# One core, three filter layers: the convolution's channel sums taken from its input, the second layer started at tile 14 while the convolution still runs

### What does this kernel compute?

```python
def ddf(x):                                    # three of these, each with weights of its own
    sf = norm_over_taps(einsum('bchw,kc->bkhw', x, Ws) + bs)
    h  = relu(x.mean(axis=(2, 3)) @ W1.T + b1) # the mean of the whole image
    cf = norm_over_taps(h @ W2.T + b2) * std
    return sum(patch[t] * cf[t] * sf[t] for t in range(9))

y = x + conv3x3(leaky(ddf1(x)), Wc) + bc       # layer 1, with a dense 3x3 convolution behind it
out = y + ddf3(relu(ddf2(y)))                  # layers 2 and 3
```

### Which lines change?

The sums of the convolution's output are no longer taken from the output. They are worked out from its input: the leaky step keeps a sum per tile, ScalarE sums the first and last column of each tile (`columns`), the first and last row and the four corners are kept once, and a small matrix, made once at the start from the convolution's weights and layer 2's first channel weights (`bmat`), turns the ten sums into what the mean gave. Layer 2 goes over its tiles in the order 14 to 23, then 0 to 13, and follows layer 1 without a break; the last three groups of the convolution run in its first three tiles, whose products GpSimd and VectorE add up as in layer 1, without PSUM. The first of them takes its taps in another order: seven products are formed with the spatial filter alone, the channel filters are worked out before tap 1, and ScalarE (`scale_products`) and VectorE multiply the seven by them afterwards. The wait of layer 3's products for the place of an addition is worked out by a general function (`freed`), which leaves out the addition of the residual.

```diff
-ADDS = tuple(len(a) for a in ADDED)
+START = 14
+EARLY = 3
+SPLIT = (1, 0)
+SPLIT_ORDER = (0, 2, 4, 5, 6, 7, 8, 1, 3)
...
+        def place(ddf, i):
+            return (i + START) % TILES if ddf == 1 else i
+        def alone(ddf, i):
+            return ddf == 0 or (ddf == 1 and i < EARLY)
+        def order(ddf, i):
+            return SPLIT_ORDER if (ddf, i) == SPLIT else range(TAPS)
+        def adds(ddf, i):
+            return ADDED[0] if alone(ddf, i) else ADDED[ddf]
...
+                    if own and k == 0:
...
+                    if (ddf, i) == SPLIT and k:
+                        pool.wait_ge(scaled, im * (len(ADDED[0]) - 1) + k)
+                    nc.gpsimd.tensor_tensor(out=total, in0=total, in1=prod[:, (SLOTS_0 if own else SLOTS)[tap], :],
                                             op=ALU.add).then_inc(sum_step, 1)
...
+                if alone(ddf, i):
+                    act.wait_ge(sum_step, added(im, ddf, i + 1))
+                else:
+                    act.wait_ge(acc_ready, im * (2 * TILES - EARLY) + (ddf - 1) * TILES + i + 1 - EARLY)
                 if ddf == 1:
-                    nc.scalar.activation(rows(img_b, i * ROWS + 1, ROWS, 1), psum_rows(acc), ACT.Relu,
+                    nc.scalar.activation(rows(img_b, place(1, i) * ROWS + 1, ROWS, 1),
+                                         flat(prod[:, par, :]) if alone(ddf, i) else psum_rows(acc), ACT.Relu,
                                          accum_out=sums[:, ds(i, 1)]).then_inc(tile_done, 1)
...
+            def scale_products(im):
+                act.wait_ge(cf_step, (im * DDFS + 1) * CF_STEPS + 8)
+                for tap in ADDED[0][1:]:
+                    slot = prod[:, SLOTS_0[tap], :]
+                    act.wait_ge(product_ready, (im * PER_IMAGE + TILES) * TAPS + SPLIT_ORDER.index(tap) + 1 + PRIMED)
+                    nc.scalar.activation(slot, slot, ACT.Copy, scale=cf[:, 1, tap:tap + 1]).then_inc(scaled, 1)
+            def columns(im, i, par):
...
+                for side in range(2):
+                    op = nc.scalar.activation(junk[:, par, side, :].unsqueeze(2),
+                                              tile[:, :, side * (W - 1):side * (W - 1) + 1], ACT.Copy,
+                                              accum_out=stats[:, 1 + side, i:i + 1])
+                op.then_inc(columns_done, 1)
...
+                if (ddf, i) == SPLIT:
+                    columns(im, TILES - 1, 1)
                 if ahead(ddf, i, 2, more):
                     round_middle(m + 2)
+                if (ddf, i) == SPLIT:
+                    deviation(im, 1)
+                    scale_products(im)
+                if ddf == 0 and i > 0:
+                    columns(im, i - 1, 1 - par)
...
-                    if ddf == 1:
-                        square(base, ddf)
-                        invert(base)
-                        round_high(base)
-                        round_middle(base)
-                        round_low(base)
-                        square(base + 1, ddf)
-                        deviation(im, ddf)
-                        first_parts(base + 1, ddf)
...
             def mean(im, ddf):
                 done, count = ((x_summed, im * PIECES + PIECES),
-                               (conv_stored, (im + 1) * GROUPS + PRIMED),
+                               (columns_done, (im + 1) * TILES + PRIMED),
                                (tile_done, finished(im, 2)))[ddf]
                 dve.wait_ge(done, count)
-                nc.vector.tensor_reduce(pooled[:], (x_sums[:], y_sums[:], sums[:])[ddf],
+                nc.vector.tensor_reduce((edges[:, 9:10], edges[:, 0:3], pooled[:])[ddf],
+                                        (x_sums[:], stats[:], sums[:])[ddf],
                                         AX_X, ALU.add).then_inc(pooled_ready, 1)
             def channel_weigh(im, ddf):
                 dve.wait_ge(pooled_ready, im * DDFS + ddf + 1)
-                nc.vector.tensor_scalar(weighted[:], w1[:, ddf, :], pooled[:, 0:1], None,
+                if ddf == 1:
+                    nc.vector.tensor_tensor(out=terms[:], in0=bmat[:],
+                                            in1=edges[:].unsqueeze(2).to_broadcast([P, STATS, HID]),
+                                            op=ALU.mult).then_inc(weigh_step, 1)
+                    dve.wait_ge(weigh_step, im + 1)
+                    nc.vector.tensor_reduce(weighted[:], terms[:].rearrange("p j m -> p m j"), AX_X,
+                                            ALU.add).then_inc(cf_step, 1)
+                    return
+                nc.vector.tensor_scalar(weighted[:], w1[:, ddf, :], (edges[:, 9:10], None, pooled[:, 0:1])[ddf], None,
                                         ALU.mult).then_inc(cf_step, 1)
...
                 def leaky(i, par):
-                    dve.wait_ge(sum_step, added(im, 0, i) + ADDS[0])
+                    dve.wait_ge(sum_step, added(im, 0, i + 1))
+                    dve.wait_ge(columns_done, im * TILES + i - 1 + PRIMED)
...
                     nc.vector.scalar_tensor_tensor(out=result[:, par, :], in0=prod[:, par, :],
                                                    scalar=SLOPE, in1=prod[:, par, :], op0=ALU.mult,
-                                                   op1=ALU.max).then_inc(leaky_done, 1)
+                                                   op1=ALU.max, accum_out=stats[:, 0, i:i + 1]).then_inc(leaky_done, 1)
...
+                        for y, part in places:
                             op = nc.vector.scalar_tensor_tensor(out=y, in0=part, scalar=bconv[:, 0:1], in1=y,
-                                                                op0=ALU.add, op1=ALU.add,
-                                                                accum_out=y_sums[:, at:at + 1])
+                                                                op0=ALU.add, op1=ALU.add)
...
-                    else:
-                        mean(im, ddf)
...
+                    elif ddf == 2:
+                        mean(im, 2)
+                        channel_filters(im, 2)
+                        dve.wait_ge(halo_b, im * 32 + 32)
...
+                            dve.wait_ge(conv_stored, convolved(im, t))
+                        if ddf == 1 and t == TILES - 1:
+                            dve.wait_ge(halo_a, im * 32 + 32)
+                        for pos, tap in enumerate(order(ddf, i)):
+                            buf = (par + pos) % 2
+                            slot = (SLOTS_0 if own else SLOTS).get(tap)
+                            if own and tap in PAIRED:
+                                dst = psum_rows(spread[buf])
+                                slot = None
+                            elif not own and tap == 0:
                                 dst = flat(prod[:, par, :])
-                            elif tap == SEED:
+                            elif not own and tap == SEED:
                                 dst = psum_rows(acc)
                             else:
...
+                            if (count := freed(im, ddf, i, slot)) is not None:
+                                dve.wait_ge(sum_step, count)
...
+                            if (ddf, i, tap) == (1, EARLY, SEED):
+                                dve.wait_ge(conv_stored, (im + 1) * GROUPS + PRIMED)
+                            dve.wait_ge(spread_ready, n * TAPS + pos + 1)
...
+                            if split and tap == 1:
+                                for part in (channel_hidden, channel_terms, channel_raw, channel_variance,
+                                             channel_deviation, channel_inverse, channel_scale):
+                                    part(im, 1)
+                                dve.wait_ge(cf_step, (im * DDFS + 1) * CF_STEPS + 8)
+                            patch = rows(source[ddf], t * ROWS + tap // 3, ROWS, tap % 3)
+                            if split and tap not in PAIRED:
+                                nc.vector.tensor_tensor(out=dst, in0=patch, in1=psum_rows(spread[buf]),
+                                                        op=ALU.mult).then_inc(product_ready, 1)
+                            else:
+                                nc.vector.scalar_tensor_tensor(
+                                    out=dst, in0=patch, scalar=cf[:, min(ddf, 1), tap:tap + 1],
+                                    in1=psum_rows(spread[buf]), op0=ALU.mult, op1=ALU.mult).then_inc(product_ready, 1)
+                            if pos == 0 and (ddf == 0 and i >= 4 or ddf == 1 and i <= EARLY):
+                                conv_store((ddf * TILES + i - 3) % GROUPS)
+                            if own and tap in PAIRED:
+                                dve.wait_ge(product_ready, n * TAPS + pos + 1 + PRIMED)
+                            if own and tap == 1:
+                                gather(ddf, i, tap, SLOTS_0[0], prod[:, par, :], buf)
+                            if own and tap == 3:
```

(141 more changed lines are left out.)

153 lines of the change are left out of this document (73 added, 80 removed).

### Where does the old version spend its time?

One profiled execution on the slowest core, in us unless ns is written; L12 is line 12 of the kernel. 1 busy time (PEld: TensorE's weight loads), 2 busy tenths in 40 slices (PEclk: granted clock), 3 DMA queues, 4 the chain that ended last, 5 costly groups with the idle time before them and its releaser, 6 DMA issues.

```text
span 13786.3 us, 239034 instructions
## 1 busy us (share of the span) xinstructions
PE 11903.4 (86%) x63847; PEld 4285.1 (31%) x63847; DVE 11918.7 (86%) x14833; ACT 4261.8 (31%) x10849; POOL 11726.1 (85%) x6536
## 2 busy tenths in 40 slices
PE   6888988889888898888988889888898888989888
PEld 2332323323233232332323333233332333323333
DVE  7888898888988889888898888988889888888888
ACT  2332423324233242332423324233242332413323
POOL 6897988979888798887988879888798887988889
PEclk9998989999899999999989999899998999989999
DMA  3241422414224142241422314223142231412313
GB/s 67 58 109 48 111 55 59 108 48 111 54 64 103 48 112 53 65 100 50 115 49 70 96 50 113 50 70 96 50 112 50 74 92 51 114 47 77 90 53 85
DMA packets 1188828, 1043.57 MB, mean 76 GB/s; under 512 B 345010, under 2 KB 1088818, under 8 KB 1187378
## 3 DMA queue, kind: packets, MB, share of 16 engines
q1 hardware_dynamic: 1187378, 1026.78, 29.2%
HBM read 400.39 MB, written 471.86 MB: 63 GB/s over the span
## 4 chain that ended last, share of the span: by engine, by line
issue 42%; PE 32%; POOL 12%; DVE 10%; POOLq 1%; ACT 1%; DVEq 1%; DMA 0%; SPq 0%; ACTq 0%
POOL prod L445 12%; PE acc L883 11%; PE acc L953 10%; PE spread L904 7%; DVE prod L793 4%; DVE img_a L738 2%; PE p_chain L857 2%; DVE acc L793 2%; DVE spread L793 1%; POOLq L442 1%; PE p_chain L863 1%; PE p_norm L872 1%; DVE prod L712 1%; PE acc L921 0%; DMA img_b<-result 0%
## 5 line engine op out<-in xcount | busy, mean ns | idle before, releaser
L445 POOL TENSOR_TENSOR prod<-prod 128x768 f32<-128x768 f32 x6144 | 11357.7, 1851 | 2021.7 <-DVE prod L793 830.7
L793 DVE SCALAR_TENSOR_TENSOR prod<-img_a,cf,spread 128x768 f32<-128x768 f32 x5760 | 5612.4, 1009 | 491.0 <-PE spread L904 426.8
L904 PE MATMUL spread<-filters,wcopy 54*128 54x384 bf16 x20736 | 3582.8, 348 | 1031.9 <-DVE prod L793 721.7
L883 PE MATMUL acc<-prod,ident 128*128 128x384 f32 x9216 | 4314.0, 552 | 182.5 <-POOL prod L430 112.4
L793 DVE SCALAR_TENSOR_TENSOR prod<-img_b,cf,spread 128x768 f32<-128x768 f32 x3072 | 3010.6, 1010 | 513.2 <-PE spread L904 464.4
L953 PE MATMUL acc<-img_b,wconv 128*64 128x384 f32 (+1 forms) x19200 | 3018.4, 522 | 412.9 <-DVE img_a L738 334.5
L904 PEld LDWEIGHTS spread<-filters,wcopy 54*128 54x128 bf16 x20736 | 981.3, 93 | 5869.3 <-DVE prod L793 3069.8
L883 PEld LDWEIGHTS acc<-prod,ident 128*128 128x128 f32 x9216 | 1410.7, 192 | 1047.1 <-issue 740.5
L953 PEld LDWEIGHTS acc<-img_b,wconv 128*64 128x64 f32 (+1 forms) x19200 | 946.2, 142 | 1412.0 <-issue 1351.7
L485 ACT ACTIVATE parts<-p_norm 128x192 bf16<-128x192 f32 x1152 | 380.4, 330 | 3088.7 <-PE p_norm L867 3088.7
L480 ACT ACTIVATE parts<-p_norm 128x192 bf16<-128x192 f32 x1152 | 380.4, 330 | 2390.7 <-DVE p_norm L641 2386.4
(11 more groups left out here) (70 smaller groups left out, 5417.6 us busy)
## 6 DMA issues: line engine op xcount, KB each, us to landing
parts_dram<-parts SPq DMA_DIRECT2D x1152, 144.0 KB, 1.8
img_b<-result SPq DMA_DIRECT2D x1536, 96.0 KB, 2.2
y_dram<-img_a SPq DMA_DIRECT2D x384, 384.0 KB, 2.7
kept<-y_dram SPq DMA_DIRECT2D x384, 384.0 KB, 3.3
result_dram<-result SPq DMA_DIRECT2D x768, 192.0 KB, 2.7
img_a<-in_x SPq DMA_DIRECT2D x330, 384.0 KB, 5.4
filters<-parts_dram SPq DMA_DIRECT2D x2304, 40.5 KB
img_a<-in_x SPq DMA_DIRECT2D x30, 432.0 KB, 5.4
```

What stands on the lines that cost most here:

```text
L445: nc.gpsimd.tensor_tensor(out=total, in0=total, in1=prod[:, (SLOTS if ddf else SLOTS_0)[tap], :], op=ALU.add).then_inc(sum_step, 1)
L793: nc.vector.scalar_tensor_tensor(out=dst, in0=rows(source[ddf], i * ROWS + tap // 3, ROWS, tap % 3), scalar=cf[:, min(ddf, 1), tap:tap + 1 ...
L883: return nc.tensor.matmul(psum_rows(acc, 2 * chunk, 2), lhsT=ident[:], rhs=flat(prod[:, slot, chunk * CHUNK:(chunk + 1) * CHUNK]), start=F ...
L904: mm = nc.tensor.matmul(psum_rows(spread[(par + tap) % 2], 2 * chunk, 2), lhsT=wcopy[c, tap, :], rhs=flat(filters[c, par, :]), start=True, ...
```

### How long did it take before?

| | before |
|---|---|
| time, median of 3 runs | 13803.17 us (13798.48 to 13805.88) |
| the profiled execution: its own time, its span | 13788.06 us, 13786.3 us |
| busy: TensorE, VectorE, ScalarE, GpSimd | 11903.4, 11918.7, 4261.8, 11726.1 us |
| GpSimd's additions (L445) | 6144 of 1851 ns |
| VectorE's products into SBUF from layers 1 and 2 (L793) | 5760 of 1009 ns |
| last mean of layer 2's input, first to last image (L650) | 430.1 to 13277.2 us, 16 of them |

### What was expected?

One chain was taken to bound the seam between layers 1 and 2, and GpSimd to pace layer 2. A gain of 20 us an image, 320 us for sixteen, less 7 us of setup, gave 13490 us, range 13400 to 13610.

### Did it help?

Change in run time: -2.3%.

The changed kernel takes 13496.65 us (median of 4 runs, 13476.05 to 13501.46) against 13804.52 us before (median of 4 runs too); the ratio is 0.9774, with a 95% interval of 0.9757 to 0.9791. That is 307.9 us, or 19.2 us for each of the 16 images. The profiled executions, 13501.46 us after and 13788.06 us before, lie 286.6 us apart.

A forecast was written before the change was run, and what follows sets the result against it.

The forecast's parts named there:

- The first tile's length: VectorE, layer 2's first tile: 13.75 us, 4.2 us and about 1 us after 1261.4, ending near 1280.4.
- a steady tile of 13.75 us: VectorE's cost for layer 2's first tile, taken as about that of a steady layer 1 tile, 13.75 us.
- 4.2 us of channel chain: Working out the channel filters within layer 2's first tile, put at 4.2 us, as from 1290.95 to 1295.1 before.
- 1 us of small work: New small work in layer 2's first tile, put at about 1 us.
- Three tiles of six additions: GpSimd, layer 2's first three tiles: 18 additions of 1.851 us, 33.3 us, ending at 1313.7.
- 21 of 9.45 us: GpSimd, layer 2's other 21 tiles at the pace before, 9.45 us each, ending near 1512.
- bare additions: GpSimd, layer 2's other 21 tiles at five additions of 1.851 us each and nothing more, ending near 1508.
- The forecast's 20 us an image: Gain per image at layer 2's end, taken as 20 us from 18 to 22; 320 us for sixteen images.
- The feared way to end slower: ScalarE's column sums or the longer leaky step delay layer 1's 24 tiles 1 us each: about 13870 us; slower: chance 0.04.
- The setup: New work once at the kernel's start, put at perhaps 7 us.

### Why was the prediction right, and which of its terms were off?

**The main cause.** The seam between layers 1 and 2 left GpSimd, which sets the pace of layer 2, idle for 38.9 us in each image, and now leaves it idle for 11.4 us. That is 27.5 us an image, by the averages over 14 images. Of these, 4.4 us went back into layer 2, whose first three tiles have six additions in place of five, 4.5 us into layer 1, above all into a longer stop of TensorE at its start, and 0.9 us into layer 3. What stays is 17.9 us an image, or 287 us for 16; the medians lie 307.9 us apart (13804.52 to 13496.65), the profiled executions 286.6.

**What each part of the change brought.** With the mean taken from the convolution's input, but the convolution finished first, the time was 0.9903 of before (13646.47 us): the mean, the channel filters and the first spatial filters left the seam, whose idle time fell to 25.1 us. With the convolution's last groups put into layer 2's first three tiles as well, but with the first products waiting for their channel filters, it was 0.9881 (13622.77 us). With these products formed ahead of the channel filters too, which is the whole change, it was 0.9774. So the early mean is worth 1.0% of the time, the overlap on top of it 0.2%, which the overlapping intervals do not tell from nothing, and the deferral on top of both 1.1%. All three kernels carry the longer stop of TensorE, so that what the early mean gives in the seam, 13.8 us or 1.6% of an image, is more than its 1.0%. The new order of layer 2's tiles and the spatial filters made ahead are in all three, and were not tested by themselves. The overlap pays only with the deferral: without it, VectorE's products still stop for 12 us, and GpSimd then waits again in the next tiles (3.2 and 2.8 us), since VectorE needs 14 us for each of the dearer tiles and GpSimd 11.3. With the deferral VectorE keeps a lead, and from its first addition to the end of layer 2 GpSimd waits for no other engine.

**The first tile's length.** The forecast put the end of layer 2's first tile 19.0 us after 1261.4 us, which it took for the end of VectorE's last product of layer 1: a steady tile of 13.75 us, 4.2 us of channel chain and 1 us of small work. The timeline of VectorE before shows that the last product ended 1.1 us earlier:

```profile
1257.43 2.85 DVE L793 SCALAR_TENSOR_TENSOR prod<-img_a,cf,spread 128x768 f32<-128x768 f32 x3
1260.20 0.60 DVE L738 SCALAR_TENSOR_TENSOR img_a<-acc,bconv,img_a 128x384 f32<-128x384 f32 x1
...
1260.74 0.61 DVE L738 SCALAR_TENSOR_TENSOR img_a<-acc,bconv,img_a 128x384 f32<-128x384 f32 x1
...
1294.49 0.15 DVE L686 TENSOR_SCALAR cf_std<-cf_std 128x1 f32<-128x1 f32 x1 [1.61 <-ACT cf_std L503]
```

The product ended at 1260.28, and 1261.4 is the end of a store of the convolution, which a steady tile holds once already. So the forecast stands for 20.1 us from the last product to the end of the tile, and 17.3 us were measured (1243.4 to 1260.7). Of the 2.8 us, 1.1 are the store that was counted twice, and 2.0 the channel chain, which took 2.2 us (1254.38 to 1256.61): its first steps, up to a multiplication on TensorE, lie ahead of that and are hidden behind a product (0.9 us), and its wait for ScalarE is 0.60 us where it was 1.61. The rest is right to 0.3 us. The seam was thus foreseen at 15.6 us of idle time and measured at 11.55 us in the same image, a term 4 us too small in the gain; the other 1.3 us are that GpSimd ended layer 1 5.8 us after the last product, where it was 4.5 us before. That lag varies from image to image, and its averages, 5.4 us before and 5.6 us after, hardly differ.

**Layer 2.** Three tiles of six additions and 21 of 9.45 us were to take 231.8 us, and with bare additions 227.7 us; the forecast went by the middle, 229.4 us, and 230.7 us were measured. So this term was right to 1.3 us, as was its reason, that GpSimd sets the pace there.

**What was not foreseen.** Layer 1 was taken as unchanged and grew by 4.5 us an image, 4.0 of them in its first tile. The reason is TensorE's stop at the loop's jump back, 3.0 us before and 6.4 us after, at all 14 jumps. With eight more setup matmuls ahead of the loop, and nothing else changed, the stop was 3.0 us again, layer 1 took 324.6 us as before the change, and the kernel ran in 13417.13 us, 0.9734 of before. The forecast's 20 us an image came out as 17.9: the seam gave 27.5 us where the forecast's terms give 22.6, layer 2 took 4.4 us where they give 2.6, and layers 1 and 3 took 4.5 and 0.9 us that were put at nothing. That the seam's error and layer 1's nearly cancelled is luck, and the forecast of 13490 us was as near as it was because of it. The 0.9 us of layer 3 are not explained: the general function for its waits was not taken out by itself, but it is also in the four other kernels that were run, where layer 3 took 252.4 to 254.9 us, against 253.2 us before the change.

**The feared way to end slower.** It was that ScalarE's column sums, or the longer leaky step, hold up each tile of layer 1. It did not come: a tile inside layer 1 takes 13.63 us after the change and 13.60 us before it (medians over 14 images, 18 tiles of each), and with the column sums of 23 tiles left out the ratio was 0.9772, where the changed kernel has 0.9774. The running sum of the leaky step was not taken out by itself; it is in the 13.63 us. The setup was put at 7 us: GpSimd's very first addition came 4.4 us later (89.5 for 85.1 us).

### What carries over to other kernels?

Where a layer waits for the mean of a linear step's output, work the mean out from the step's input: here that, with the next layer's spatial filters made ahead, took 13.8 us out of a seam of 38.9. Then look at the engine that sets the pace behind the seam, not at the one that fills it: work hidden in the next tiles is worth little if the pacing engine runs dry there, and a factor that comes late can be multiplied in afterwards to keep its supplier ahead. After any change to the code ahead of a loop, read the idle time at the loop's first instruction again.

### What did the runs show of the hardware?

TensorE stopped for 3.0 us at each jump back to the head of its loop in the kernel before, and for 6.4 us in the changed one, in two parts, the second between a weight load and its own matmul. Moving the loop by eight matmuls took the second part away and was worth 0.4% of the time. Three kernels in which TensorE's instructions ahead of its loop stayed as they were (the deferral undone, the convolution run whole before layer 2, the column sums left out) kept the long stop, at 91.6 / 14 = 6.5, 88.3 / 14 = 6.3 and 91.2 / 14 = 6.5 us. The Trainium skill, page "Runtime: NRT & Kernel Launch", section "Instruction fetch mechanics", says that an engine fetches its instructions ahead in order and in blocks, and that a taken branch out of what it holds has to wait for a fetch. The stop of 3 us at each jump agrees with that, though the traces have no record of a fetch beside it. That a second wait can follow, depending on where the loop lies, is shown by the moved loop alone. What TensorE waits for there stays open: one shift was tried, and no other place of the loop.
